# Attention keys and values of three batches made in an earlier stage and kept in memory

### What does this kernel compute?

```python
x = x + ssm(ctx, layernorm(x))          # selective scan over ctx, gated by x
x = x + experts(layernorm(x))           # top-1 of 32 masked ternary experts
x = x + attention(layernorm(x), ctx)    # 32 heads of 16
x = x + mlp(layernorm(x))               # 4-bit weights, gate/up/down

def attention(x, ctx, pos):
    q = (x @ Wq).reshape(b, n, 32, 16)
    k, v = jnp.split(ctx @ Wkv, 2, axis=-1)
    q, k = rope(q, pos), rope(k, pos)
    w = softmax(q @ k.T / 4)
    return (w @ v).reshape(b, n, 512) @ Wout + bout
```

### What was edited?

In the state-space stage's last batch TensorE also projects keys and values of batches 1 to 3: 24 units (3 batches, 4 row tiles, keys or values), one in each pass from the seventh to the thirtieth. ScalarE copies each unit out of PSUM three passes later and sends it to DRAM (`keys`, `vals`).

```diff
+                def project_unit(i):
+                    nb, t, of = units[i]
...
+                    for c in range(CK):
+                        mm = nc.tensor.matmul(psI[:, i % 2, :], ctxP[:, nb, c, PAD + t * P:PAD + (t + 1) * P], Wkv[:, c, cols], start=(c == 0), stop=(c == CK - 1))
+                    mm.then_inc(unit_done, 1)
...
+                    if b == B - 1 and 0 <= j - UNIT_AT < len(units):
+                        project_unit(j - UNIT_AT)
...
+                    if b == B - 1:
+                        i = j - UNIT_AT - KEPT_AFTER
+                        if 0 <= i < len(units):
+                            keep_unit(i)
+                        if 1 <= i:
+                            send_unit(i - 1)
```

```diff
+                def prepare_keys(t):
...
+                    nc.gpsimd.tensor_tensor(by_sin, whole, sin, ALU.mult).then_inc(key_work, 1)
+                    pool.wait_ge(key_work, work + 1)
+                    nc.gpsimd.tensor_tensor(whole, whole, cos, ALU.mult).then_inc(key_work, 1)
+                    pool.wait_ge(key_work, work + 2)
+                    nc.gpsimd.tensor_tensor(c2[:, :, 0], c2[:, :, 0], s2[:, :, 1], ALU.subtract).then_inc(key_work, 1)
+                    nc.gpsimd.tensor_tensor(c2[:, :, 1], s2[:, :, 0], c2[:, :, 1], ALU.add).then_inc(key_work, 1)
...
+                    nc.gpsimd.tensor_copy(rows[:, :, 0, 0, :], heads_of(k)).then_inc(key_work, 1)
+                    pool.wait_ge(key_work, work + 5)
+                    nc.gpsimd.tensor_tensor(rows[:, :, 0, 1, :], heads_of(k), rows[:, :, 0, 0, :], ALU.subtract).then_inc(key_work, 1)
+                    nc.gpsimd.tensor_copy(rows[:, :, 1, 0, :], rows[:, :, 0, 0, :]).then_inc(keys_done, 1)
+                    pool.wait_ge(key_work, work + 6)
+                    nc.gpsimd.tensor_copy(rows[:, :, 1, 1, :], rows[:, :, 0, 1, :]).then_inc(keys_done, 1)
...
                     nc.gpsimd.tensor_tensor(nm_lo, mx[:, m % 3], nm_hi, ALU.subtract).then_inc(nm_done, 1)
+                    if b + 1 < B and 0 <= m - KEYS_AT < NT:
+                        prepare_keys(m - KEYS_AT)
+                    if b + 1 < B and m == BIAS_AT:
+                        add_bias()
```

```diff
                 def project_next():
-                    turn_rows(0)
-                    turn_rows(1)
-                    project_values(0)
-                    project(pe, 1)
-                    turn_rows(2)
-                    turn_rows(3)
-                    for k in range(2, LAST):
-                        project(pe, k)
-                    project_values(1)
-                    project_values(2)
+                    for n in range(NT):
+                        turn_rows(n)
+                    project(pe, 0)
+                    turn_heads(0)
+                    turn_heads(1)
+                    project(pe, 1)
+                    turn_heads(2)
+                    turn_heads(3)
+                    project(pe, 2)
+                    project(pe, 3)
+                    for c in range(DT):
+                        out_product(0, c)
+
+                def continue_out(s, n):
+                    p = (s + LEAD) * 2 + n // 2
+                    if not first and p < (NT - 1) * DT:
+                        out_product(1 + p // DT, p % DT)
...
-                    if i == 1:
+                    if i == 1 and first:
                         pe.wait_ge(v_done, NT)
+                    if i < 2 and not first:
+                        pe.wait_ge(added, 2 * (i + 1))
...
                     for k in range(LAST):
                         rotate(dve, chain, k)
-                        if k >= 2:
-                            low_parts(dve, k - 1)
-                    low_parts(dve, LAST - 1)
+                        low_parts(dve, k)
```

More of the change, by code:

```diff
@@ L92, in stage_ssm @@
     BEGIN, STEP = 4, 4
+    H, HD = 32, 16
+    HV = HD + 1
+    UNIT_AT, KEPT_AFTER, KEY_SLOTS, VALUE_SLOTS = 6, 3, 4, 2
+    keys, vals = early
     with ExitStack() as ctx:
@@ L138, in stage_ssm @@
             "h_done", "summed", "y_done", "turned", "own", "added"))
+        wkv_in, v_ones, unit_done, unit_kept = (sem(n) for n in ("wkv_in", "v_ones", "unit_done", "unit_kept"))
+        k_sent = [sem(f"k_sent{i}") for i in range(KEY_SLOTS)]
+        v_sent = [sem(f"v_sent{i}") for i in range(VALUE_SLOTS)]
+        units = [(nb, t, of) for nb in range(1, B) for t in range(NT) for of in ("keys", "values")]
         def steps(b, hh):
@@ L307, in soften, with keep_unit, send_unit @@
                     nc.scalar.activation(part, part, ACT.Ln, bias=1.0).then_inc(l_done, 1)
+                def keep_unit(i):
+                    nb, t, of = units[i]
+                    n = i // 2
+                    act.wait_ge(unit_done, i + 1)
+                    if of == "keys":
+                        if n == 0:
+                            act.wait_ge(y_done, W * HALVES * (B - 1))
+                        if n >= KEY_SLOTS:
+                            act.wait_ge(k_sent[n % KEY_SLOTS], 16 * (n // KEY_SLOTS))
+                        nc.scalar.activation(k_out[:, n % KEY_SLOTS, :], psI[:, i % 2, :], ACT.Copy).then_inc(unit_kept, 1)
+                    else:
+                        if n == 0:
+                            act.wait_ge(v_ones, 1)
+                        if n >= VALUE_SLOTS:
+                            act.wait_ge(v_sent[n % VALUE_SLOTS], 16 * (n // VALUE_SLOTS))
+                        nc.scalar.activation(v_out[:, n % VALUE_SLOTS, :].rearrange("p (h e) -> p h e", h=H)[:, :, 0:HD],
+                                             psI[:, i % 2, :].rearrange("p (h d) -> p h d", h=H), ACT.Copy).then_inc(unit_kept, 1)
+                def send_unit(i):
+                    nb, t, of = units[i]
+                    n = i // 2
+                    rows = slice(((nb - 1) * NT + t) * P, ((nb - 1) * NT + t + 1) * P)
+                    act.wait_ge(unit_kept, i + 1)
+                    if of == "keys":
+                        act.dma_start(keys[rows, :], k_out[:, n % KEY_SLOTS, :]).then_inc(k_sent[n % KEY_SLOTS], 16)
+                    else:
+                        act.dma_start(vals[rows, :], v_out[:, n % VALUE_SLOTS, :]).then_inc(v_sent[n % VALUE_SLOTS], 16)
                 act.dma_start(w_in, ins["in_proj_wT"].rearrange("(c p) e -> p c e", p=P)).then_inc(w_loaded, 16)
@@ L361, in _ @@
                             soften(b + 1, 0)
+                    if b == B - 1:
[4 more added lines that the diff above has]
+                            send_unit(i - 1)
+                for i in range(HALVES * DS - UNIT_AT - KEPT_AFTER, len(units)):
+                    keep_unit(i)
+                    send_unit(i - 1)
+                send_unit(len(units) - 1)
+                for slots in (k_sent, v_sent):
+                    for s in slots:
+                        act.wait_ge(s, 16 * (len(units) // 2 // len(slots)))
             @block.gpsimd
@@ L954, in stage_experts, with stage_attention @@
         sp_.clear()
-def stage_attention(nc, X, ident, ident16, gate, results, ahead, late, ins):
+def stage_attention(nc, X, ident, ident16, gate, results, ahead, early, late, ins):
     H, HD = 32, 16
@@ L1027, in stage_attention @@
         KEYS = 1
-        MIXED = ((KEYS, 0), (KEYS, 1), (0, 0), (KEYS, 2), (0, 1), (KEYS, 3), (0, 2), (0, 3))
         KEYS_FIRST = tuple((s, t) for s in (KEYS, 0) for t in range(NT))
-        LAST = len(MIXED)
+        QUERIES = tuple((0, t) for t in range(NT))
         STEPS = NT * NG
@@ L1060, in steps, with ring_order @@
                 yield s, divmod(s, NT), divmod(s + LEAD, NT)
-        def ring_order(b, ob):
-            order = [(b, "proj", k) for k in range(1 if b else 0, LAST)]
+        def ring_order(b):
+            order = [(b, "proj", k) for k in range(NT if b else 2 * NT)]
             for s, (g, kt), (m, mk) in steps():
@@ L1068, in ring_order @@
                         order.append((b, "score", (m * NT + mk) * NT + n))
-                    if piece_at(s, n, ob):
-                        order.append((b, *piece_at(s, n, ob)))
                 if kt == 1 and g >= 1:
                     order.append((b, "results", g - 1))
-                if s == EARLY and b + 1 < B:
-                    order.append((b + 1, "proj", 0))
             return order
-        order = [item for b in range(B) for item in ring_order(b, b - 1 if b else None)]
+        order = [item for b in range(B) for item in ring_order(b)]
         place = {item: r for r, item in enumerate(order)}
@@ L1090, in batch @@
             first = run == "first"
-            h_turned, xo_done, o_proj, biased, added = (None if first else p_.sem(n) for n in ("h_turned", "xo_done", "o_proj", "biased", "added"))
+            h_turned, xo_done, o_proj, added = (None if first else p_.sem(n) for n in ("h_turned", "xo_done", "o_proj", "added"))
+            biased, key_work, keys_done = (p_.sem(n) if b + 1 < B else None for n in ("biased", "key_work", "keys_done"))
```

(116 more changed lines are left out.)

150 lines of the change are left out of this document (73 added, 77 removed).

### Where does the old version spend its time?

The page is one execution under the profiler, slowest core; times in us unless marked ns, Lnnn a source line. Parts: engine busy times, 40 slices in busy tenths (PEclk is TensorE's granted clock), DMA queues, the critical chain, the costliest instruction groups (busy, mean ns, idle before and its releaser), DMA issues. The chain is left out here.

```text
span 1656.0 us, 18682 instructions
## 1 busy us (share of the span) xinstructions
PE 1427.8 (86%) x5884; PEld 576.4 (35%) x5884; DVE 1334.6 (81%) x1958; ACT 842.5 (51%) x1141; POOL 710.0 (43%) x558
## 2 busy tenths in 40 slices
PE   4898997997675689579978998899899888999998
PEld 1343433433223333223234334333432333443433
DVE  6888979979998977699965987797688599666654
ACT  4676556656436200227723772475267444656564
POOL 2988998989991613320220022002100233343433
PEclk8899998998897799779999999999999999999999
DMA  7455555545547994660043005201500500000000
GB/s 259 120 143 145 154 140 141 153 137 150 157 130 211 217 201 134 218 127 14 11 89 67 11 10 102 46 14 35 109 11 14 106 0 0 27 1 26 1 26 26
DMA packets 149216, 152.36 MB, mean 92 GB/s; under 512 B 95344, under 2 KB 95344, under 8 KB 148352
## 3 DMA queue, kind: packets, MB, share of 16 engines
q1 hardware_dynamic: 53104, 104.07, 22.3%
q10 hardware_dynamic: 88848, 21.93, 7.2%
q0 software_dynamic: 7168, 25.17, 6.6%
HBM read 134.11 MB, written 12.85 MB: 89 GB/s over the span
## 5 line engine op out<-in xcount | busy, mean ns | idle before, releaser
L1600 DVE TENSOR_REDUCE att_mx<-att_ring 128x1 f32<-128x512 f32 x512 | 321.0, 684 | 30.5 <-PE att_ring L1270 30.0
L373 POOL TENSOR_TENSOR ssm_dBu<-ssm_du,ssm_BC 128x1024 f32<-128x1024 f32 x128 | 303.3, 2379 | 17.1 <-DVE ssm_du L409 17.1
L1459 ACT ACTIVATE att_Pr<-att_psT 128x1024 f32<-128x1024 f32 x256 | 248.8, 1021 | 113.3 <-PE att_psT L1288 111.6
L267 PE MATMUL ssm_psY<-ssm_hC,ident 128*128 128x512 f32 x512 | 251.7, 627 | 34.4 <-POOL ssm_hC L380 17.7
L337 ACT ACTIVATE ssm_dA<-ssm_delta,ssm_negA 128x512 f32<-128x512 f32 x256 | 165.2, 681 | 158.9 <-DVE ssm_hC L429 157.5
L1834 POOL TENSOR_TENSOR mlp_both<-mlp_first,mlp_third 128x512 f32<-128x512 f32 x88 | 126.9, 1442 | 218.0 <-ACT mlp_first L1954 103.6
L474 DVE TENSOR_TENSOR_SCAN ssm_dA<-ssm_dA,ssm_dBu 128x512 f32<-128x512 f32 x160 | 191.8, 1217 | 26.1 <-ACT ssm_dA L337 23.5
L2068 DVE SCALAR_TENSOR_TENSOR mlp_first<-mlp_psQ,mlp_s_gu,mlp_first 128x512 f32<-128x512 f32 x176 | 131.7, 748 | 96.7 <-ACT mlp_first L1954 86.3
L1270 PE MATMUL att_ring<-att_KT,att_QT 64*128 64x512 f16 x512 | 163.1, 400 | 18.7 <-DVE att_Pr L1189 5.3
L1664 POOL CAST att_nm<-att_mx 128x16 f16<-128x16 f32 x32 | 8.1, 253 | 380.2 <-DVE att_mx L1600 380.2
L267 PEld LDWEIGHTS ssm_psY<-ssm_hC,ident 128*128 128x128 f32 x512 | 97.8, 198 | 183.4 <-issue 94.7
(11 more groups left out here) (281 smaller groups left out, 2041.7 us busy)
## 6 DMA issues: line engine op xcount, KB each, us to landing
ssm_BC<-bc_rows SPq DMA_DIRECT2D x128, 512.0 KB, 4.8
moe_W<-in_masksT POOLq DMA_DIRECT2D x32, 512.0 KB, 9.1
late_words<-in_gate_upT SPq DMA_DIRECT2D x32, 176.0 KB, 4.2
X<-in_x SPq DMA_DIRECT2D x4, 1024.0 KB, 10.7
rows<-moe_XP SPq DMA_DIRECT2D x4, 1024.0 KB, 15.9
out_x<-X SPq DMA_DIRECT2D x3, 1024.0 KB, 4.2
mlp_Wd<-in_downT SPq DMA_DIRECT2D x8, 352.0 KB, 9.6
ssm_ctxP<-in_ctxT SPq DMA_DIRECT2D x4, 512.0 KB, 12.3
```

Of the source, the lines that this page charges most:

```text
L267: nc.tensor.matmul(psY[:, w, :], ident[:], hC[:, w, g % RC, :], start=False, stop=(n == DS - 1)).then_inc(summed, 1)
L373: nc.gpsimd.tensor_tensor(dBu[:, g % RB], du[:, b % 2, hh * W:(hh + 1) * W, :], BC[:, g % RING, 0, :].unsqueeze(1).broadcast_to([P, W, S]) ...
L1459: nc.scalar.activation(Pr[:, i % NP_], psT[:, i % 2], ACT.Exp).then_inc(exp_done, 1)
L1600: nc.vector.tensor_reduce(mx[:, m % 3, qt, row_order(j)], bank(("score", i)), AX.X, ALU.max, negate=True).then_inc(maxed, 1)
```

### How fast was the old version?

| what | before |
|---|---|
| median of 3 runs | 1653.84 us |
| profiled execution: its own time / its span | 1657.91 us / 1656.0 us |
| TensorE busy in the span | 1427.8 us (86%) |
| VectorE busy | 1334.6 us (81%) |
| ScalarE busy | 842.5 us (51%) |
| GpSimd busy | 710.0 us (43%) |
| mean granted TensorE clock | 0.939 |

### What was predicted before the run?

It took TensorE as pacemaker in the three passages between batches: 18 us won in each, 54 in all, less 5 us in the state-space stage and 3 us for GpSimd's key work, giving 1608 us, range 1590 to 1636.

### Faster or slower?

New time over old: 0.9567, so faster.

The changed kernel takes 1581.51 us, the median of 4 runs (1577.36 to 1583.13), against 1652.71 us for the kernel before beside it: a ratio of 0.9567, 95% interval 0.9538 to 0.9595, or 71 us less. The forecast was 1608 us. By the first instruction of each stage in the two timelines, the profiled executions divide as follows.

A forecast was written before the change was run, and what follows sets the result against it.

The forecast's parts named there:

- the price of a passage: Attention, three passages between batches: the change saves about 18 us in each, 54 in all.
- the first score 6 to 7 us earlier: Start of a passage: with only queries, head turns and first output tile left, the first score comes 6 to 7 us earlier.
- the way from there to the first exponential 8 us shorter: Middle of a passage: 24 maxima at 0.684 us and four additions give about 19 us in place of 27.
- 4 us for pieces of the output projection behind it: End of a passage: no output pieces left behind the first exponentials, which cost another 4 us before.
- the middle term: Passage from first score to first exponential: about 19 us in place of 27.
- should shrink by about 2: Output projection in a passage: wider products should cut its 16.8 us of TensorE by about 2.
- GpSimd's key work: Attention groups: seven operations of up to 1.3 us a tile should fit between two groups' maxima; 3 us allowed.
- the 15 allowed: State-space stage's last batch: 24 units of 1.9 us fill TensorE; 5 us lost expected, up to 15.
- The way to end slower: Key work outlasts a group, delaying maxima; state-space units cost 15 us, passages give 10 each: about 1700 us; slower 0.05.

### Why the prediction missed

The forecast was 1608 us, 46 us less than the kernel before; the kernel came out 71 us less, below the range of 1590 to 1636. The direction and the place were right, and the sizes were not.

The main cause of the measured outcome: attention lost 89.2 us in the profiled executions (620.0 to 530.8), 79 of them in the three passages between batches, and the state-space and experts stages gave back 14.8 us. A passage here goes from a batch's last exponential to the end of the next batch's first eight. The larger part is the key and value tiles that left the passages. With that part, and with the new places of the bias and of the maxima's transposes, but with the output projection back in its ring of three banks, attention fell by 58.1 us and the kernel took 1618.35 us, the early work's price of about 15 us in it. The output projection's move into the score banks alone took 32.6 us off attention, and the kernel took 1624.6 us. The medians give the same order: 34.3 us faster with that price paid, against 28.0.

The step that failed is the price of a passage. The forecast gave each 18 us: the first score 6 to 7 us earlier, the way from there to the first exponential 8 us shorter, and 4 us for pieces of the output projection behind it. From batch 1 to batch 2 the passage shrank by 25.6 us, and all three terms were too small. TensorE's busy time fell by 15.6 us, close to the work that the forecast saw leave (7.6 us of keys, as much of values and about 2 saved by wider output products, 17 in all). Its idle time fell as well, from 11.5 to 1.5 us, and only the middle term allowed for a part of those 10 us.

- The first score came 8.8 us earlier: 5.4 us of work, and 3.4 us of waiting that the forecast put at nothing. Before, TensorE had waited 1.2 us twice in its projections for VectorE, which had keys and queries to rotate, and 1.3 us for transposed keys. With early keys and values but the old output projection, its idle time in this stretch fell from 4.5 to 1.1 us.
- From the first score to the first exponential the passage lost 10.5 us: 3.5 us of work and 7.0 of waiting. With the output projection's move alone TensorE's idle time there fell from 7.1 to 0.2 us; with the early keys and values alone it was still 6.0.
- Behind the first exponential it lost 6.3 us, not 4. This was work: the three pieces left there were 6.8 us of TensorE.

Of the output projection the forecast said that it "should shrink by about 2". Its products did not shrink (16.8 us before, 17.1 after); what its move removed was mostly waiting. With its move alone TensorE's idle time in the passage fell by 7.9 us and its busy time by 2.9; with the early keys and values alone by 3.7 and 12.0. A piece in the ring held one of three banks, and its addition stood in VectorE's order before the next maxima. So the engines took turns, and VectorE stood about 1 us for each piece. Then TensorE also waited 4.20 us for the transposed maxima with output products still unmade. When pieces of 256 columns were kept but made outside the ring, in lumps, attention took 540.5 us, against 561.9 with the pieces in the ring. When they were also spread evenly over the scores, in whole rows of 512 columns, it took 530.8. So about two thirds of that gain go with leaving the ring and a third with the even spread.

By its terms, over three passages:

- First score 6 to 7 us earlier each, about 20 in all: it was 11.1, 8.8 and 8.8, together 28.8.
- From first score to first exponential 27 to 19 us, 24 in all: together 30.7. The estimate of the new length was close, 17.2 us to the first subtracted product.
- Another 4 us behind the first exponentials, 12 in all: 7.9, 6.3 and 5.3, together 19.5.
- Left out: the last eight exponentials of batches 0 to 2 grew shorter by 2.5 us each, 7.6 in all, and the next batch's first key tile had been made among them; batch 0's own start gave 2.4.
- GpSimd's key work, for which 3 us were allowed, cost nothing: 7.2 us a tile (eight operations, where the forecast counted seven) in groups of 10.8 us, and the six middle groups took 63.6 us before and after.

These make 89.0 us where the forecast had 51, 54 less 3 for the key work. On the other side the state-space stage lost 10.0 us, not 5, though within the 15 allowed: TensorE was full and owed sums at the end, and VectorE waited 8.5 us for them in place of 2.3. The experts' 4.8 us were not forecast; there the granted clock stayed at 0.50 for longer, for a reason that stays open. With the state-space part alone the kernel took 1667.85 us, a ratio of 1.0077, about 15 us for both.

The way to end slower, by GpSimd's key work delaying the maxima, did not come about: GpSimd waited 2.2 to 3.2 us for each next group's maxima.

### What carries over to other kernels?

When work leaves a stretch, price the waits that it imposed as well: add up the busy and idle time of the limiting engine there, and ask of each idle piece whether the leaving work made it. A ring of buffers that two kinds of work share in a fixed order makes producer and consumer take turns; in this kernel a second set of banks, free at that moment, was worth more by the waits it removed (7.9 us a passage) than by shorter work (2.9). Work that depends on the input alone can go to a stage where its engine has slack, but that slack is used up at once: 45 us of products in a stage's last batch cost 10 to 12 us there.

### What did the runs show of the hardware?

GpSimd's additions of the bias were shorter in their new place. Timeline of the kernel before (VectorE and GpSimd, start us, busy us), with two steps of VectorE's decoding (of the 4-bit weights) beside them, and the same steps alone:

```profile
972.36 2.08 DVE L1521 TENSOR_SCALAR late_words<-late_words,late_shift 128x1408 int32<-128x1408 int32 x1
...
976.36 2.59 DVE L1523 SCALAR_TENSOR_TENSOR late_words<-late_words,late_sign 128x1408 int32<-128x1408 int32 x1
...
977.42 2.65 POOL L1640 TENSOR_TENSOR X<-X,late_bout 128x512 f32<-128x512 f32 x1
...
985.08 1.01 DVE L1521 TENSOR_SCALAR late_words<-late_words,late_shift 128x1408 int32<-128x1408 int32 x1
...
987.35 1.62 DVE L1523 SCALAR_TENSOR_TENSOR late_words<-late_words,late_sign 128x1408 int32<-128x1408 int32 x1
```

GpSimd's timeline of the kernel after, where the additions stand beside maxima:

```profile
1054.71 4.96 POOL L1721 TENSOR_TENSOR X<-X,late_bout 128x512 f32<-128x512 f32 x4
```

Side by side, the addition took 2.65 us and the decoding step of L1523 2.59; apart from each other they took 1.24 (4.96 / 4) and 1.62. The addition ended 1.12 us after that step did (980.07 and 978.95), nearly its own length: it had waited for the step. Beside the maxima, which VectorE reads from PSUM, GpSimd slowed nothing: they take 684 ns with GpSimd at 0.6 and at 14 of 20 us. The Trainium skill, page "SBUF — State Buffer", section "SBUF: two separate sides", says that VectorE and GpSimd share one pair of ports, which VectorE needs for an operation in a 2-port mode, or for one with two SBUF inputs against a GpSimd operation that reads SBUF, and that the loser waits for the whole instruction. By that rule, the trace agrees: the step of L1523 has two such inputs and the maxima have none. The step of L1521 has one input and was slowed too (2.08 us beside an addition, 1.01 alone), as the rule has it for a 2-port mode; whether it ran in one, no run here shows.
